# VectorE's row statistics in slots 5 to 8, quantized pieces behind the additions of projection banks

**Profiler page.** The page is one execution under the profiler, slowest core; times in us unless marked ns, Lnnn a source line. Parts: engine busy times, 40 slices in busy tenths (PEclk is TensorE's granted clock), DMA queues, the critical chain, the costliest instruction groups (busy, mean ns, idle before and its releaser), DMA issues.

```text
span 3613.7 us, 90468 instructions; the slowest of 8 cores (3574.7 to 3613.7 us)
## 1 busy us (share of the span) xinstructions
PE 3479.1 (96%) x34530; PEld 1950.7 (54%) x34562; DVE 2656.3 (74%) x3511; ACT 1535.5 (42%) x1967; POOL 1145.2 (32%) x1596
## 2 busy tenths in 40 slices
PE   7899999999989999999999999999999999999999
PEld 6677777766767644444444444444444444444444
DVE  3343337887778878788878887788878887888786
ACT  3555554433334343344334433444334433443343
POOL 1111112333333223343334333343334333433341
PEclk9999999999999999999999999999999999999999
DMA  9666665556665767778777887788787777787776
GB/s 213 189 189 189 209 209 173 180 186 187 202 195 180 230 178 174 176 185 190 175 177 185 189 172 173 183 185 184 174 182 182 189 172 183 183 191 170 183 177 196
DMA packets 498022, 672.04 MB, mean 186 GB/s; under 512 B 355712, under 2 KB 355968, under 8 KB 495744
## 3 DMA queue, kind: packets, MB, share of 16 engines
q0 software_dynamic: 105840, 356.60, 37.2%
q1 hardware_dynamic: 391760, 309.66, 35.1%
HBM read 501.49 MB, written 89.13 MB: 163 GB/s over the span
## 4 chain that ended last, share of the span: by engine, by line
PE 81%; DVE 6%; DMA 5%; DVEq 4%; issue 3%; ACT 1%; POOL 0%; SPq 0%; ACTq 0%; POOLq 0%
PE pp L759 40%; PE pp L792 20%; PE pp L626 11%; PE pp L707 5%; DVE q L1162 2%; DVEq L1161 1%; PE pp L628 1%; DMA x_ln<-x 1%; DMA stage<-wdT 1%; PE pp L608 1%; DMA xk<-xnb 1%; DMA stage<-wuT 1%; PE pp L687 1%; DMA wgu<-wgu_scr 1%; DMA stage<-wgT 1%
## 5 line engine op out<-in xcount | busy, mean ns | idle before, releaser
L759 PE MATMUL pp<-wgu,xk 128*128 128x512 fp8e4 x4096 | 946.2, 379 | 3.8 <-ACT T L945 3.0
L556 POOL DMA_DIRECT2D ring<-wdn_scr x860 | 471.0, 548 | 1311.2 <-PE pp L792 1172.7
L792 PE MATMUL pp<-ring,dA 128*128 128x512 fp8e4 x3472 | 836.7, 380 | 1.1 <-DMA ring<-wdn_scr 1.1
L628 PE MATMUL pp<-xn_fm,wqkv_sb 128*64 128x256 bf16 x6144 | 752.9, 279 | 13.8 <-issue 13.8
L626 PE MATMUL pp<-xn_fm,wqkv_sb 128*64 128x256 bf16 x6144 | 752.0, 279 | 13.5 <-issue 7.5
L759 PE MATMUL pp<-wgu,xS 128*128 128x512 fp8e4 x3072 | 714.9, 379 | 5.5 <-DVE T L1238 5.4
L626 PEld LDWEIGHTS pp<-xn_fm,wqkv_sb 128*64 128x64 bf16 x6144 | 657.4, 112 | 68.5 <-issue 46.2
L628 PEld LDWEIGHTS pp<-xn_fm,wqkv_sb 128*64 128x64 bf16 x6144 | 657.5, 112 | 12.4 <-issue 12.4
L759 PEld LDWEIGHTS pp<-wgu,xk 128*128 128x128 f16 x4096 | 399.9, 98 | 488.3 <-issue 9.0
L792 PEld LDWEIGHTS pp<-ring,dA 128*128 128x128 f16 x3472 | 339.9, 98 | 412.0 <-issue 4.2
L759 PEld LDWEIGHTS pp<-wgu,xS 128*128 128x128 f16 x3072 | 299.6, 98 | 370.3 <-issue 16.1
(11 more groups left out here) (122 smaller groups left out, 3335.1 us busy)
## 6 DMA issues: line engine op xcount, KB each, us to landing
ring<-wdn_scr POOLq DMA_DIRECT2D x860, 256.0 KB, 4.4
x_ln<-x SPq DMA_DIRECT2D x64, 512.0 KB, 7.5
stage<-wuT POOLq DMA_DIRECT2D x64, 512.0 KB, 4.7
stage<-wgT POOLq DMA_DIRECT2D x64, 512.0 KB, 5.1
x_res<-x SPq DMA_DIRECT2D x64, 512.0 KB, 10.6
stage<-wdT POOLq DMA_DIRECT2D x64, 512.0 KB, 5.2
xnew_scr<-x_res SPq DMA_DIRECT2D x64, 512.0 KB, 6.2
xnb<-xnew_scr SPq DMA_DIRECT2D x64, 512.0 KB, 4.7
```

The lines of the kernel that those rows point to most:

```text
L556: g.dma_start(out=ring[w % 6][:], in_=dn_source(h)).then_inc(SM[f"s_rw{w % 6}"], 16)
L628: ins = t.matmul(bank[64:128, hh * 256:(hh + 1) * 256], w, xf[:, m * 512 + 256:(m + 1) * 512], start=(m == 0), stop=(m == 7))
L759: ins = t.matmul(bank[:, h * 512:(h + 1) * 512], row[:, m * 128:(m + 1) * 128], w[:, m * 512:(m + 1) * 512], start=(m == 0 and i in (0, 1, ...
L792: ins = t.matmul(P[4 + i % 2][:], rows[i][:, m * 128:(m + 1) * 128], wt[:, (m % 4) * 512:(m % 4 + 1) * 512], start=(m == 0 and i in (0, 1, ...
```

**Starting point.**

| | us |
|---|---|
| time, median of 3 runs | 3612.12 (3602.42 to 3613.55) |
| profiled execution | 3615.22 |
| its span, slowest core (core 2) | 3613.7 |
| spans of the 8 cores | 3574.7 to 3613.7 |
| TensorE busy | 3479.1 (96%) |
| VectorE busy | 2656.3 (74%) |
| ScalarE busy | 1535.5 (42%) |
| GpSimd busy | 1145.2 (32%) |

**Task.**

```python
# x: (32, 2048, 1024) float32; layernorm without gain, eps 1e-5
def attn(x):                       # attention over the 16 heads of ONE token
    q, k, v = split((x @ Wqkv.T).reshape(b, n, 16, 192), 64)
    a = softmax(einsum('bnhd,bngd->bnhg', q, k) / 8.0)
    return einsum('bnhg,bngd->bnhd', a, v).reshape(b, n, 1024) @ Wproj.T + bproj
def wq(w):                         # ternary weights
    s = 1.0 / clip(mean(abs(w)), 1e-5)
    return clip(round(w * s), -1, 1) / s
def aq(x):                         # 8-bit activations per row
    s = 127.0 / clip(max(abs(x), -1), 1e-5)
    return clip(round(x * s), -128, 127) / s
def bitlinear(x, w): return aq(x) @ wq(w).T
def ffn(x):                        # w_gate, w_up: 4096x1024, w_down: 1024x4096
    return bitlinear(silu(bitlinear(x, w_gate)) * bitlinear(x, w_up), w_down)
x = x + attn(layernorm(x))
x = x + ffn(layernorm(x))
```

**Modification.** The tables that give VectorE's duties their slots change in two lines. The statistics of the next tile move from slots 5, 7, 8 and 9 to 5, 6, 7 and 8. Of the eleven pieces, those of slots 8, 10, 13, 15 and 16 move to slots 9, 11, 14, 16 and 17; the others stay. GpSimd reads the same table for its stores and loads, so these follow. No instruction is added or removed.

```diff
-STAT_SLOT = {5: 0, 7: 1, 8: 2, 9: 3}
+STAT_SLOT = {5: 0, 6: 1, 7: 2, 8: 3}
...
-QUANT_SLOTS = (1, 4, 6, 8, 10, 12, 13, 15, 16, 18, 19)
+QUANT_SLOTS = (1, 4, 6, 9, 11, 12, 14, 16, 17, 18, 19)
```

**After the run.** Slower: a run takes 0.93% more time than it did.

The kernel after takes 3647.8 us (median of 4 runs, 3638.21 to 3653.65) against 3612.84 us (4 runs, 3602.42 to 3616.03): ratio 1.0093, 95% interval 1.0058 to 1.0128. It is slower by 35 us, and the forecast of 3607 us, range 3592 to 3624, missed. Where a ratio is missing further down, too few undisturbed runs were left to give one.

A forecast was written before the change was run, and what follows sets the result against it. TensorE was taken to set the attention stage's time, with VectorE adding only the projection's waits for additions. 3.6 - 3 left about 0.6 us over nine tiles, some 5 us: 3612.1 - 5 = 3607 us, range 3592 to 3624.

The forecast's parts named there:

- TensorE wins up to 9.9 us: Attention stage, tiles 7 to 15: the projection's matmuls wait 9.9 us in 7 places for additions; at most this, 0.27%, is won.
- the softmax comes about 3 us later: Slot 20, VectorE: the piece releasing the last piece's load runs about 3.4 us later, so the softmax comes about 3 us later.
- both nearly cancel at the next tile's first addition: Next tile's first addition: 3.6 us earlier less 3 us later leaves about 0.6 us, over nine tiles some 5 us.
- VectorE was late at the first addition: Tile's first addition: it began without waiting for its bank, behind slot 8's piece, which took 3.6 us with gaps.
- the statistics cost nothing by moving: VectorE before a tile's first addition: the statistics only change places and all stay in front of it; no work added.
- the pieces crowd before the softmax: Slots 16 to 19: pieces 8 to 10 crowd there; the load before a tile's last piece took 9.96 us.
- the saved 3.6 us: Tile's first addition: with slot 8's piece moved behind it, it would come 3.6 us earlier if nothing else moved.
- The strongest way to the other side: Crowded loads delay the softmax 5 us or more, first additions 1.5 to 2 us, near 3628; slower by over 0.3%: 0.21.

**Why the prediction was wrong.**

The prediction said: the first addition of a tile comes earlier and TensorE wins up to 9.9 us; the softmax comes about 3 us later; both nearly cancel at the next tile's first addition; 5 us are won. The kernel became 35 us slower (3612.8 to 3647.8 us, ratio 1.0093).

The main cause: the softmax's first half on VectorE comes too late, because four weight pieces instead of three now stand between the tile's last addition and it, each made only when its load has come. It started 12.6 us after TensorE had begun slot 20, against 7.1 before. ScalarE runs strictly in order and waits in its exponential for the softmax; the copies that empty the banks of the next tile's transposes stand behind it, and TensorE stands still for them. TensorE's wait for these copies rose from 3.2 to 36.1 us, as a mean of eight cores. The number that shows the cause is that of one run: with all moves of the change kept, and only the last piece of a tile taken from slot 19 to slot 21, behind the softmax's start, the time was 1.0005 of before (0.9984 to 1.0027), and that wait was 4.3 us.

Point by point:

- That VectorE was late at the first addition, and that the piece in front of it was why: right. With the piece behind it, TensorE's wait for the additions fell from 11.1 to 1.6 us. Counting this as a gain was wrong. From the softmax to that addition VectorE took 3.6 us less than before (35.7 to 32.1), but the softmax itself began 5.5 us later, so the addition would have come 2 us later than before for a TensorE on time. The wait fell only because TensorE took 5.3 us longer over the same stretch (38.5 to 43.8). How much the earlier addition is worth with the softmax on time, no run tells: the run that took the last piece from in front of the softmax put it in front of that addition, and the wait was back at 11.3 us.
- That the statistics cost nothing by moving: right. Moved alone they gave 0.9981 of before, 0.9957 to 1.0005.
- That the pieces crowd before the softmax, because a buffer is loaded again only after the piece two before: right in kind. It is not only the last two moved pieces that do it. Those alone gave 1.0086, the pieces of slots 8, 10 and 13 alone (with the statistics) 1.0070.
- That the softmax comes about 3 us later: too small. It came 5.5 us later. VectorE was busy 2.8 us more between the last addition and the softmax, and waited 1.8 us more for loads; the prediction counted one piece and no more waiting. ScalarE's wait for it grew from 12.3 to 56.1 us, or 4.9 us a tile over nine tiles.
- That this lateness reaches TensorE only through the first addition of the next tile, where the saved 3.6 us meet it: this is the step that failed. It followed VectorE's order alone and left out who else waits for the softmax. ScalarE waits for it in the same tile, with TensorE's transposes behind, and nothing was saved there to meet it. The strongest way to the other side, 3628 us, had the right delay and the same wrong road.
- Left out as well: here the price of a wait was more than its length. After 4.05 us without work the granted clock was 0.50 (1.2 GHz) for 4.64 us, in which TensorE ran 60 matmuls, against 100 in 4.30 us before the wait. Over a run the matmuls of one line of the q, k and v products took 8.3 us more, beside 20.3 us more of waits; the spans grew by 32.3 us, all as means of eight cores.

One thing stays open. With ScalarE's copies put ahead of its exponential, and the pieces as in the change, two runs gave 3609.4 and 3631.7 us. The waits of TensorE fell from 93.4 to 74.7 us and moved from the transposes to the next tile's first product, but how much time that order is worth was not settled.

**What to carry to other kernels.**

When work is moved later on an engine, list what now comes late behind it and, for each such result, every engine that waits for it, with what stands behind that wait in the same queue; an idle engine in front of a wait can be the one that holds the critical engine up. Work fed through two buffers is tied to the work two places ahead. So the time in which an engine waits for such loads is not free room for one more piece: with one piece more in that stretch, the waits for loads were 6.9 us against 6.8 before with two pieces moved, and 8.6 with all five. A wait that vanishes from the critical engine is a gain only if no other grew: compare the sum of its waits, here 73.1 against 93.4 us.

**What was not expected of the hardware.**

The clock's share was larger than thought: 4.05 us of standing still on TensorE were followed by 4.64 us at a granted clock of 0.50 before 1.00 was granted again. The transfers for the stage buffers landed in 3.5 to 14.2 us in the kernel after, with a median of 5.0 (620 to 1180 us):

```profile
DMA to landing us min/median/max: 3.5/5.0/14.2
```

In the kernel before it was much the same:

```profile
DMA to landing us min/median/max: 3.5/5.2/12.5
```

The load of the last piece before the late softmax took 9.76 us, from 1096.40 us on, so about twice the median. The stretches of core 1 around it (us; busy of TensorE, its weight loads, VectorE, ScalarE and GpSimd, each with its instructions; then granted clock, DMA share, GB/s):

```profile
1075.00:1090.00 15.00, 15.00 (x224) 9.55 (x220) 12.18 (x15) 2.35 (x4) 6.66 (x10) 1.00 0.85 268
1090.00:1106.00 16.00, 12.72 (x290) 10.19 (x286) 7.01 (x7) 4.69 (x8) 4.97 (x7) 0.89 1.01 300
...
1120.00:1150.00 30.00, 30.00 (x620) 23.76 (x616) 24.59 (x36) 14.67 (x27) 10.47 (x13) 1.00 0.33 94
```

So the loads that this softmax hangs on fall into the busiest part of the tile, at 300 GB/s against 94 behind it. That they are slow for this reason was not tested.
